# Block numbers of a graph network's list passes: read one by one, or eight at a time into registers

## The chip, the cores and the metric

The kernel runs on one core of a Trainium2 chip. The core has TensorE (matrix products), VectorE, ScalarE, GpSimd and SyncE, each with a sequencer of its own that fetches instructions, evaluates addresses in registers, waits on semaphores and hands work to its engine. The metric is the device time of one execution in microseconds; a time is the median of several runs. The profile calls the engines PE (and PEld for its weight loads), DVE, ACT, POOL and SP; a q behind the name (DVEq) is the engine's sequencer.

## What is computed

Four layers of a graph network run over 6250 nodes of 128 features and 200000 edges, each followed by a residual sum and a normalisation. Two of them, an attention layer over the destinations of the edges and one over their sources, are where the change lies. The first, cut to what matters:

```python
e = leaky_relu(a_src[src] + a_dst[dst], 0.2)
m = segment_max(e, dst)
e = exp(e - m[dst])
alpha = e / (segment_sum(e, dst)[dst] + 1e-16)
out = segment_sum(h[src] * alpha[:, :, None], dst)
```

The second computes `q[row] . k[col]` for each edge and head, a softmax over all edges with segment sums, and again a weighted segment sum of `v[col]`.

## The kernel before

Nodes are kept in 49 blocks of 128. The edges have been sorted into lists, by destination or by source, and are padded so that each *group* of 256 list entries (two columns of 128) touches the nodes of one block only. There are 832 groups in a list. A table in the on-chip memory, one row of integers, gives the block number of each group (`block_dst`, `block_src`).

A segment sum or maximum of a group is a matrix product with a one-hot matrix: VectorE compares a ramp with the local node numbers (`make_hot`, L1536), TensorE multiplies the rows of the edges by it (`multiply`, L1521 and L1523), and VectorE adds the 128 sums to the columns of the group's block in `acc` (`add`, L1546), or takes the maximum into `maxa` (`take_peaks`, L1567). To look up node values for the edges of a group, TensorE transposes the one-hot matrix (`turn`, L1489), ScalarE copies it from the accumulation banks (L1451), and TensorE multiplies it by the block's columns (`look`, L1499). `add`, `take_peaks` and `look` need the block number as an address: each reads it from the table into a register of its engine's sequencer, with `value_load` (L1542, L1563, L1495).

`pass_phase` makes such a pass. There are four of them, one after the other with barriers and other phases in between:

- "max": GpSimd gathers rows from memory by index (L1442), ScalarE and VectorE build diagonal matrices, TensorE multiplies, VectorE reduces and takes the maximum.
- "gat": SyncE loads the rows that "max" kept; VectorE runs seven stages for a group (scores, one-hot, `add`), ScalarE two, TensorE `multiply`, `look` and `turn`.
- "logit": GpSimd gathers rows, TensorE runs `look` and `turn`, VectorE forms the scores.
- "value": SyncE loads the kept rows in quarters of a ring (L1390), ScalarE sets the weights, GpSimd multiplies rows by weights (L1428), TensorE runs `multiply`, VectorE `make_hot` and `add`.

The order of work is written out by hand. `turns` gives each engine its stages with a lag in groups: for VectorE in "value", one-hot of group g, then `add` of group g - 3. The first 8 groups are unrolled; then a loop of 103 turns runs over 8 groups each, and at its end a branch (L1360) goes back to its head; the last few lagging stages are unrolled again. The engines meet through semaphores that count groups: `add` waits until TensorE has multiplied its group, `make_hot` has no wait of its own and lies ahead of it in VectorE's order, and SyncE loads a quarter anew when TensorE has multiplied what was in it.

Of the kernel before, what the change touches and what calls it, by code (L numbers as in the profile page):

```python
# [27 lines left out]
NB = -(-N // P)  # L28
# [19 lines left out]
GB = BODY // G  # L48
# [1263 lines left out]
def pass_phase(nc, k, name, which, table, row, kind):  # L1312
# [31 lines left out]
    blocks = k.block_of[which]  # L1344
# [5 lines left out]
    prod = k.wk[:, 0:2 * G * C].rearrange("p (s t c) -> p s t c", s=2, t=G)  # L1350
    qk = k.wk[:, 2 * G * C:2 * G * C + 2 * G * H2].rearrange("p (s c) -> p s c", s=2)

    def turns(eng, stages):

        for j in range(GB):
            for lag, stage in stages:
                if j >= lag:
                    stage(j - lag, 0, j - lag)
        with eng.Fori(1, IT) as i:  # L1360
            for j in range(GB):
                for lag, stage in stages:
                    stage(i * GB + j - lag, i, j - lag)
        for j in range(max(lag for lag, _ in stages)):
            for lag, stage in stages:
                if j < lag:
                    stage(NG + j - lag, IT, j - lag)

    def wait(eng, sem, count):

        if not (isinstance(count, int) and count <= 0):
            eng.wait_ge(sem, count)

    def arrived(eng, i, j):
        if from_lists:
            eng.wait_ge(loaded[ring(j) // QUARTER], i * 16 + (16 if j >= 0 else 0))
            return
        for t in range(G):
            eng.wait_ge(k.gathered[(G * j + t) % BODY], i * 16 + base + (16 if j >= 0 else 0))

    def ring(j):
        return G * (j % GB)
# [4 lines left out]
    with nc.Block() as block:  # L1387
# [6 lines left out]
        if from_lists:  # L1394
            @block.sync
            def _(sp):
                for q in range(QUARTERS):
                    load_quarter(sp, 0, q)
                with sp.Fori(1, IT) as i:
                    for q in range(QUARTERS):  # L1400

                        sp.wait_ge(matched, i * GB + (q + 1) * (QUARTER // G) - GB)
                        load_quarter(sp, i, q)
# [43 lines left out]
        def _(act):  # L1447
# [27 lines left out]
            if kind == "sum":  # L1475
                return
            turns(act, {"max": [(0, diagonals)],
                        "gat": [(3, exp_scores), (0, turn_hot)],
                        "logit": [(0, turn_hot)],
                        "value": [(0, weights)]}[kind])  # L1480

        @block.tensor
        def _(pe):
            def turn(g, i, j):

                pe.wait_ge(hot, g + 1)
                wait(pe, copied, g - 1)
                for t in range(G):
                    last = pe.transpose(tb[j % 2][:, t * P:(t + 1) * P], k.oneh[:, ring(j) + t, :],  # L1489
                                        k.ident[:, :])  # L1490
                last.then_inc(turned, 1)

            def look(g, i, j):

                b = pe.value_load(blocks[0:1, bass.ds(g, 1)], min_val=0, max_val=NB - 1)  # L1495
                pe.wait_ge(copied, g + 1)
                wait(pe, scored, g - 1)
                for t in range(G):
                    last = pe.matmul(vb[j % 2][:, t * looks:(t + 1) * looks],  # L1499
                                     k.hot_t[:, j % 2, t * P:(t + 1) * P], near[:, bass.ds(b * looks, looks)],  # L1500
                                     start=True, stop=True)
                last.then_inc(looked, 1)

            def multiply(g, i, j):

                pe.wait_ge(hot, g + 1)
                if kind == "max":
                    wait(pe, reduced, g + 1 - MAX_RING)
                else:
                    wait(pe, added, g + 1 - SUM_RING)  # L1510
                if kind == "sum":
                    arrived(pe, i, j)
                else:
                    pe.wait_ge(ready, g + 1)
                if kind == "max":
                    pe.wait_ge(ready_too, g + 1)
                for t in range(G):
                    oh = k.oneh[:, ring(j) + t, :]
                    if kind == "max":
                        rhs = diag[:, j % MAX_RING, t, :, :].rearrange("p h c -> p (h c)")  # L1520
                        last = pe.matmul(k.psum[G * (j % MAX_RING) + t][:, :], oh, rhs, start=True, stop=True)  # L1521
                    else:
                        last = pe.matmul(agg[j % SUM_RING][:, 0:width], oh, k.gat[:, ring(j) + t, 0:width],  # L1523
                                         start=(t == 0), stop=(t == G - 1))
                last.then_inc(matched, 1)

            turns(pe, {"gat": [(5, multiply), (2, look), (0, turn)],
                       "logit": [(2, look), (0, turn)],
                       "value": [(1, multiply)]}.get(kind, [(0, multiply)]))

        @block.vector
        def _(dve):
# [6 lines left out]

            def add(g, i, j):  # L1540

                b = dve.value_load(blocks[0:1, bass.ds(g, 1)], min_val=0, max_val=NB - 1)  # L1542
                dve.wait_ge(matched, g + 1)
                wait(dve, added, g)
                mine = k.acc[:, bass.ds(b * width, width)]
                dve.tensor_tensor(mine, mine, agg[j % SUM_RING][:, 0:width], ALU.add).then_inc(added, 1)  # L1546
# [13 lines left out]
                dve.tensor_reduce(peaks[:, j % 2, :], view, AX.XY, ALU.max).then_inc(reduced, 1)  # L1560

            def take_peaks(g, i, j):
                b = dve.value_load(blocks[0:1, bass.ds(g, 1)], min_val=0, max_val=NB - 1)  # L1563
                dve.wait_ge(reduced, g + 1)
                wait(dve, added, g)
                mine = k.maxa[:, bass.ds(b * H1, H1)]
                dve.tensor_tensor(mine, mine, peaks[:, j % 2, :], ALU.max).then_inc(added, 1)  # L1567
# [66 lines left out]
            elif width:  # L1634
                link(dve, dve.memset(k.acc[:, 0:NB * width], 0.0))
            turns(dve, {
                "sum": [(0, make_hot), (2, add)],
                "max": [(2, reduce_peaks), (0, make_hot), (0, diagonal), (2, take_peaks)],
                "gat": [(3, sum_scores), (4, message), (3, lean_scores), (0, make_hot), (3, lower_scores), (6, add),
                        (3, bound_scores)],  # L1640
                "logit": [(3, multiply_endpoints), (4, scale_logits), (0, make_hot), (4, cut_logits),
                          (3, sum_heads)],
                "value": [(0, make_hot), (3, add)]}[kind])

def gather_phase(nc, k, name, rows, strips, total):
# [564 lines left out]
```

## Time and profile before

| | us |
|---|---|
| median of 3 runs | 14808.11 |
| lowest, highest | 14798.45, 14813.31 |
| the profiled execution | 14804.47 |
| its span in the profile | 14802.5 |
| PE busy in the span | 11004.6 (74%) |
| DVE busy | 8733.2 (59%) |
| POOL busy | 7119.9 (48%) |
| ACT busy | 3745.4 (25%) |

The span goes from the first to the last instruction. The four passes follow each other in it: "max" from 6360 to 8510 us, "gat" from 8515 to 10306, "logit" from 10548 to 12682, "value" from 12740 to 13837. Instructions of a sequencer (register steps, branches, semaphore waits) do not count as busy time of an engine; they have rows of their own, with q behind the engine's name. A row of instructions by line reads: line, engine, operation, out<-in, shapes, count, then busy us, mean ns of one, then the idle time of the engine just before them and what ended it.
### The profile page before, as it was taken

Reading aid. Unit: us, or ns where it says so; the run is one execution under the profiler, and the core shown is the slowest. Engines: PE = TensorE matmul, PEld = TensorE weight load, DVE = VectorE, ACT = ScalarE, POOL = GpSimd, SP = SyncE. Lnnn points to the kernel's source line nnn. Section 1 sums busy time; section 2 is a strip of 40 time slices with the busy share of each in tenths; the row PEclk is TensorE's granted clock in tenths of the full one; section 3 lists DMA queues with packets and bytes.
Section 4 is the critical chain, followed back from the end, with each engine's and each line's share of the span. In section 5 each row is a group of like instructions: output and inputs, shape, how many; then the busy total and the mean of one; then the engine's idle time right before and its main releaser. Section 6 shows DMA issues by size and latency. Waiting matters only on the chain. (4 is left out here: it accounts for less than half of the span.)

```text
span 14802.5 us, 259754 instructions
## 1 busy us (share of the span) xinstructions
PE 11004.6 (74%) x44783; PEld 7803.4 (53%) x44784; DVE 8733.2 (59%) x33003; ACT 3745.4 (25%) x12262; POOL 7119.9 (48%) x7336
## 2 busy tenths in 40 slices
PE   5999985566661779667777799998477777577497
PEld 4777762466651444322222289998344444466344
DVE  7555468588886110367777666666555555666601
ACT  0222210122210000168888722222111111111100
POOL 1777777777777000067777600000377777444100
PEclk9555557555555889789999955555555555666698
DMA  0000000567774657465555622222355555433174
GB/s 26 2 2 2 2 2 17 141 194 195 202 195 114 222 204 280 145 119 107 107 107 107 93 64 63 63 63 54 100 156 156 156 156 156 88 100 100 36 272 163
DMA packets 1812383, 1676.69 MB, mean 113 GB/s; under 512 B 271444, under 2 KB 1664048, under 8 KB 1773712
## 3 DMA queue, kind: packets, MB, share of 16 engines
q1 hardware_dynamic: 1291008, 1199.97, 26.8%
q0 software_dynamic: 234960, 339.86, 11.3%
q10 hardware_dynamic: 286272, 135.29, 3.2%
q8 instruction: 49, 0.80, 0.0%
q14 instruction: 94, 0.77, 0.0%
HBM read 1160.30 MB, written 514.00 MB: 113 GB/s over the span
## 5 line engine op out<-in xcount | busy, mean ns | idle before, releaser
L1442 POOL DMA_INDIRECT acc<-tab_kv,idx x1664 | 1595.0, 959 | 2582.8 <-POOLq L2155 2058.2
L1442 POOL DMA_INDIRECT room<-tab_h,idx x1664 | 1596.1, 959 | 2118.4 <-POOLq L2155 1582.1
L1521 PE MATMUL banks<-acc,room 128*128 128x512 f32 x3328 | 1654.6, 622 | 543.2 <-ACT acc L1471 352.8
L915 POOL DMA_INDIRECT by_dst<-x,h x1568 | 1707.4, 1089 | 543.2 <-issue 477.4
L1523 PE MATMUL banks<-room 128*128 128x132 f32 (+1 forms) x6656 | 1690.0, 410 | 309.5 <-DVE room L1536 265.6
L915 POOL DMA_INDIRECT by_src<-big,h x1568 | 1680.2, 1072 | 492.5 <-issue 476.8
L1471 ACT ACTIVATE acc<-ident,room 128x128 f32<-128x128 f32 x5824 | 1759.8, 391 | 458.0 <-DMA room<-tab_h,idx 428.3
L1536 DVE TENSOR_SCALAR room<-ramp,loc 128x128 f32<-128x128 f32 x6656 | 1752.5, 309 | 23.3 <-issue 21.3
L1523 PEld LDWEIGHTS banks<-room 128*128 128x128 f32 x6656 | 1441.0, 299 | 493.8 <-DVE room L1536 191.1
L1521 PEld LDWEIGHTS banks<-acc,room 128*128 128x128 f32 x3328 | 576.9, 193 | 1620.2 <-issue 1462.0
L1489 PE MATMUL banks<-ident,room 128*128 128x128 f32 x3328 | 1092.9, 431 | 318.5 <-DVE room L1536 314.5
L1499 PE MATMUL banks<-h,room 128*128 x3328 | 1008.4, 458 | 395.2 <-ACT room L1451 285.3
L1560 DVE TENSOR_REDUCE room<-banks 128x4 f32<-128x1024 f32 x832 | 1018.9, 1225 | 453.5 <-PE banks L1521 437.5
L1212 DVE SCALAR_TENSOR_TENSOR acc<-acc,h,banks 128x128 f32<-128x128 f32 x3966 | 1092.0, 344 | 257.3 <-DMA cells<-acc 256.9
L1499 PEld LDWEIGHTS banks<-h,room 128*128 128x128 f32 x3328 | 770.7, 322 | 717.2 <-issue 716.9
L1451 ACT ACTIVATE room<-banks 128x256 f32<-128x256 f32 x1664 | 625.9, 376 | 1846.4 <-PE banks L1489 1846.2
L1683 PE MATMUL banks<-big,h 128*128 128x448 f32 x2744 | 1036.6, 541 | 17.0 <-DMA big<-cells 17.0
L597 PE MATMUL banks<-room 50*128 50x50 f32 x3136 | 1038.9, 430 | 0.0
L1546 DVE TENSOR_TENSOR acc<-acc,banks 128x132 f32 (+1 forms) x1664 | 489.2, 294 | 760.3 <-issue 584.2
L1714 DVE COPY acc<-banks 128x448 f32<-128x448 f32 x18 | 11.2, 625 | 1566.9 <-PE banks L1683 1565.4
L1607 DVE TENSOR_TENSOR room<-acc,banks 128x256 f32<-128x256 f32 x832 | 350.5, 421 | 887.3 <-DMA acc<-tab_kv,idx 809.4
L1105 PE MATMUL banks<-we2t,idx 128*128 128x8 f32 x3328 | 760.5, 358 | 141.3 <-ACT big L1145 138.7
(422 smaller groups left out, 16638.0 us busy)
## 6 DMA issues: line engine op xcount, KB each, us to landing
big<-cells SPq DMA_DIRECT2D x262, 1568.0 KB
cells<-acc SPq DMA_DIRECT2D x1985, 64.0 KB, 1.5
cells<-acc ACTq DMA_DIRECT2D x1984, 64.0 KB
head_rows<-room SPq DMA_DIRECT2D x416, 264.0 KB, 3.7
room<-head_rows SPq DMA_DIRECT2D x416, 264.0 KB, 2.9
acc<-w_rows SPq DMA_DIRECT2D x208, 512.0 KB
value_rows<-acc SPq DMA_DIRECT2D x416, 256.0 KB, 2.9
room<-value_rows SPq DMA_DIRECT2D x416, 256.0 KB, 2.9
```

The costliest lines, as they stand in the source:

```text
L597: pe.matmul(self.look_bank[g % 2][:, m % 4 * 64:m % 4 * 64 + NB1], self.turn_sb[g % 2][:, m % 4 * P:(m % 4 + 1) * P], self.tables[m % 4], ...
L915: pool.indirect_dma_start(self.target, bass.IndirectOffsetOnAxis(self.slots[:, t:t + 1], axis=0), self.rec[:, t, :], None).then_inc(self.s ...
L1212: dve.scalar_tensor_tensor(k.cells[:, c * SIDE + m, :], before, k.cell_flag[:, bass.ds(j * (2 * SUB) + s * SUB + c * SIDE + m, 1)], cell_b ...
L1442: pool.indirect_dma_start(far[:, m % BODY, 0:row], None, table, bass.IndirectOffsetOnAxis(k.idx[:, m:m + 1], axis=0)).then_inc(k.gathered[ ...
L1471: last = act.activation(diag[:, j % MAX_RING, t, hd, :], k.ident[:, :], ACT.Copy, scale=k.gat[:, ring(j) + t, C + hd:C + hd + 1])
L1489: last = pe.transpose(tb[j % 2][:, t * P:(t + 1) * P], k.oneh[:, ring(j) + t, :], k.ident[:, :])
L1499: last = pe.matmul(vb[j % 2][:, t * looks:(t + 1) * looks], k.hot_t[:, j % 2, t * P:(t + 1) * P], near[:, bass.ds(b * looks, looks)], star ...
L1521: last = pe.matmul(k.psum[G * (j % MAX_RING) + t][:, :], oh, rhs, start=True, stop=True)
L1523: last = pe.matmul(agg[j % SUM_RING][:, 0:width], oh, k.gat[:, ring(j) + t, 0:width], start=(t == 0), stop=(t == G - 1))
L1536: last = dve.tensor_scalar(k.oneh[:, ring(j) + t, :], k.ramp[:, :], k.loc[:, bass.ds(i * BODY + G * j + t, 1)], None, ALU.is_equal)
L1560: dve.tensor_reduce(peaks[:, j % 2, :], view, AX.XY, ALU.max).then_inc(reduced, 1)
L1683: pe.matmul(k.psum[b][:, 0:WID], rows[:, src, :], strips[m % ring][:, b * WID:(b + 1) * WID], start=(src == 0), stop=(src == NB - 1)).then ...
```

## The change

Inside the loop of a pass, the block numbers of a turn's eight groups are read at the loop's head with one instruction, into eight registers, and the stages use those; the table's offset is the stage's lag (`reads`). The unrolled groups ahead of the loop and behind it still read one number each. All these reads now leave out the check of the number's bounds at run time.

```diff
--- before.py
+++ after.py
@@ -1350,17 +1350,34 @@
     prod = k.wk[:, 0:2 * G * C].rearrange("p (s t c) -> p s t c", s=2, t=G)
     qk = k.wk[:, 2 * G * C:2 * G * C + 2 * G * H2].rearrange("p (s c) -> p s c", s=2)
 
-    def turns(eng, stages):
-
-
+    numbered = {}
+
+    def read_blocks(eng, at, count):
+
+        _, values = nc.values_load_multi_w_load_instructions(
+            blocks[0:1, bass.ds(at, count)], engines=[eng.engine], min_val=0, max_val=NB - 1,
+            skip_runtime_bounds_check_because="the table holds block numbers clamped to the last block")
+        return values
+
+    def block_number(eng, g, j):
+
+        values, lag = numbered[eng.engine]
+        return values[j + lag] if values else read_blocks(eng, g, 1)[0]
+
+    def turns(eng, stages, reads=None):
+
+        numbered[eng.engine] = (None, reads)
         for j in range(GB):
             for lag, stage in stages:
                 if j >= lag:
                     stage(j - lag, 0, j - lag)
         with eng.Fori(1, IT) as i:
+            if reads is not None:
+                numbered[eng.engine] = (read_blocks(eng, i * GB - reads, GB), reads)
             for j in range(GB):
                 for lag, stage in stages:
                     stage(i * GB + j - lag, i, j - lag)
+        numbered[eng.engine] = (None, reads)
         for j in range(max(lag for lag, _ in stages)):
             for lag, stage in stages:
                 if j < lag:
@@ -1492,7 +1509,7 @@
 
             def look(g, i, j):
 
-                b = pe.value_load(blocks[0:1, bass.ds(g, 1)], min_val=0, max_val=NB - 1)
+                b = block_number(pe, g, j)
                 pe.wait_ge(copied, g + 1)
                 wait(pe, scored, g - 1)
                 for t in range(G):
@@ -1526,7 +1543,8 @@
 
             turns(pe, {"gat": [(5, multiply), (2, look), (0, turn)],
                        "logit": [(2, look), (0, turn)],
-                       "value": [(1, multiply)]}.get(kind, [(0, multiply)]))
+                       "value": [(1, multiply)]}.get(kind, [(0, multiply)]),
+                  reads={"gat": 2, "logit": 2}.get(kind))
 
         @block.vector
         def _(dve):
@@ -1539,7 +1557,7 @@
 
             def add(g, i, j):
 
-                b = dve.value_load(blocks[0:1, bass.ds(g, 1)], min_val=0, max_val=NB - 1)
+                b = block_number(dve, g, j)
                 dve.wait_ge(matched, g + 1)
                 wait(dve, added, g)
                 mine = k.acc[:, bass.ds(b * width, width)]
@@ -1560,7 +1578,7 @@
                 dve.tensor_reduce(peaks[:, j % 2, :], view, AX.XY, ALU.max).then_inc(reduced, 1)
 
             def take_peaks(g, i, j):
-                b = dve.value_load(blocks[0:1, bass.ds(g, 1)], min_val=0, max_val=NB - 1)
+                b = block_number(dve, g, j)
                 dve.wait_ge(reduced, g + 1)
                 wait(dve, added, g)
                 mine = k.maxa[:, bass.ds(b * H1, H1)]
@@ -1640,7 +1658,8 @@
                         (3, bound_scores)],
                 "logit": [(3, multiply_endpoints), (4, scale_logits), (0, make_hot), (4, cut_logits),
                           (3, sum_heads)],
-                "value": [(0, make_hot), (3, add)]}[kind])
+                "value": [(0, make_hot), (3, add)]}[kind],
+                reads={"max": 2, "gat": 6, "value": 3}.get(kind))
 
 
 def gather_phase(nc, k, name, rows, strips, total):
```

In the built program the loop of "value" on VectorE reads, from its head to the addition of the first group (ISA is a step in registers; in the rows of the profile it is FUSED_REGOPS or, the last of the pair behind the load, SEQ_ASSERT), before:

```order
L1360 ISA
L1536 TENSOR_SCALAR room<-ramp,loc 128x128
L1536 ISA
L1536 TENSOR_SCALAR room<-ramp,loc 128x128
L1542 ISA
L1542 TENSOR_LOAD block_src
L1542 ISA x2
L1543 REGISTER_ALU
L1546 ISA
L1546 TENSOR_TENSOR acc<-acc,banks 128x136
```

and now:

```order
L1374 ISA
L1357 TENSOR_LOAD block_src
L1554 ISA
L1554 TENSOR_SCALAR room<-ramp,loc 128x128
L1554 ISA
L1554 TENSOR_SCALAR room<-ramp,loc 128x128
L1561 REGISTER_ALU
L1564 ISA
L1564 TENSOR_TENSOR acc<-acc,banks 128x136
```

The read went from between the one-hots and the addition of each group to the head of the turn; the seven groups behind it have the rows from L1554 on alone.

On TensorE, the head of the loop of "gat" (`multiply` of one group, then `look` of another; `nodev` holds the node values), before:

```order
L1360 ISA
L1372 REGISTER_ALU
L1523 MATMUL banks<-room 128x132 x2
L1495 ISA
L1495 TENSOR_LOAD block_dst
L1495 ISA x2
L1496 REGISTER_ALU
L1372 REGISTER_ALU
L1499 ISA
L1499 MATMUL banks<-nodev,room 128x8 x2
```

and now:

```order
L1374 ISA
L1357 TENSOR_LOAD block_dst
L1523 REGISTER_ALU
L1389 REGISTER_ALU
L1540 MATMUL banks<-room 128x132 x2
L1513 REGISTER_ALU
L1389 REGISTER_ALU
L1516 ISA
L1516 MATMUL banks<-nodev,room 128x8 x2
```

Here the read stood behind the multiplication of each group, and stands now ahead of the first one of the turn.

## Rows read from the trace of the kernel before

**Rows 1.** By stretches: us, engines busy (instructions), TensorE clock, DMA share, GB/s.

```profile
6360.00:8510.00 2150.00, 1654.60 (x3328) 576.90 (x3328) 1603.78 (x4165) 1761.46 (x5826) 1593.71 (x1662) 0.98 0.54 105
8515.00:10306.00 1791.00, 1721.85 (x8320) 1636.51 (x8320) 1233.36 (x6656) 401.94 (x1664) 0.00 (x0) 0.56 0.26 62
10548.00:12682.00 2134.00, 1486.89 (x4991) 1016.71 (x4990) 1246.41 (x5819) 320.80 (x832) 1594.58 (x1664) 0.50 0.56 153
12740.00:13837.00 1097.00, 818.63 (x3328) 669.03 (x3328) 727.70 (x2499) 179.58 (x825) 503.88 (x832) 0.67 0.34 99
```

**Rows 2.** Instruction groups: busy us, mean ns, idle before, releasers; "gat", then "value".

```profile
L1546 DVE TENSOR_TENSOR acc<-acc,banks 128x132 f32 x831 | 243.0, 292 | 414.2 <-issue 413.3 <-DVE acc L1546 0.5 <-PE banks L1523 0.3
...
L1546 DVE TENSOR_TENSOR acc<-acc,banks 128x136 f32 x832 | 245.9, 296 | 345.6 <-issue 170.9 <-PE banks L1523 165.7 <-DVE acc L1546 1.8
```

**Rows 3.** Sequencer of VectorE at L1542 in "value": count, ns min/median/max, starts.

```profile
L1542 DVEq FUSED_REGOPS  x1646: 53/190/190, 12750.6 to 13829.5; - x183
L1542 DVEq TENSOR_LOAD <-block_src x824: 298/303/320, 12750.3 to 13829.2; - x165
L1542 DVEq SEQ_ASSERT  x824: 23/23/33, 12750.8 to 13829.7; - x165
```

**Rows 4.** Waits of GpSimd, us, times, longest: "max", then "logit".

```profile
POOL room L1442 <- issue: 501.8, 1550, 8.0
...
POOL acc L1442 <- issue: 501.0, 1598, 8.0
```

**Rows 5.** Loop branches of VectorE, with first and last start: "gat", then "value".

```profile
L1360 DVEq COMPARE_BRANCH  x103: 50/56/74, 8546.4 to 10296.9; - x103
...
L1360 DVEq COMPARE_BRANCH  x102: 56/56/74, 12762.6 to 13822.2; - x102
```

**Rows 6.** Register reads elsewhere: eight numbers (L990), one number (L1046).

```profile
L990 SPq TENSOR_LOAD <-acc x248: 522/596/827, 2602.0 to 4634.9; - x124
L990 ACTq TENSOR_LOAD <-acc x248: 538/558/986, 2719.7 to 4635.0; - x124
...
L1046 SPq TENSOR_LOAD <-acc x1: 452/452/452, 4642.1 to 4642.1; - x1
```

**Rows 7.** Timeline of VectorE in "value": start us, us, instruction.

```profile
13300.62 0.30 DVE L1546 TENSOR_TENSOR acc<-acc,banks 128x136 f32 x1 [0.27 <-issue]
13300.83 0.48 DVE L1536 TENSOR_SCALAR room<-ramp,loc 128x128 f32<-128x128 f32 x2
...
13308.08 0.30 DVE L1546 TENSOR_TENSOR acc<-acc,banks 128x136 f32 x1 [0.18 <-issue]
13308.61 0.29 DVE L1536 TENSOR_SCALAR room<-ramp,loc 128x128 f32<-128x128 f32 x1 [0.23 <-issue]
```

**Rows 8.** L1536 in "value" (mean; min/median/max) and GpSimd's multiplication.

```profile
L1536 DVE TENSOR_SCALAR room<-ramp,loc 128x128 f32<-128x128 f32 x1664 | 540.4, 364 | 22.5 <-issue 21.3
...
L1536 DVE TENSOR_SCALAR room<-ramp,loc x1664: 272/282/741, 12745.8 to 13831.7; 128x128 f32<-128x128 f32 x185
...
L1428 POOL TENSOR_TENSOR room<-room 128x256 f32<-128x256 f32 x832 | 503.9, 627 | 656.4 <-DMA room<-value_rows 572.5 <-ACT room L1460 83.9
```

**Rows 9.** Kept rows in "value": SyncE queue's wait; DMA issues, KB, us to landing.

```profile
SPq L1390 <- PE banks L1523: 794.5, 404, 3.5
...
room<-value_rows SPq DMA_DIRECT2D x414, 256.0 KB, 2.9
```

**Rows 10.** Timeline of TensorE in "gat" at 1.2 GHz, one group and the next.

```profile
9207.09 1.09 PE L1523 MATMUL banks<-room 128*128 128x132 f32 x4
9207.97 0.86 PE L1499 MATMUL banks<-nodev,room 128*128 x4
...
9209.14 1.09 PE L1523 MATMUL banks<-room 128*128 128x132 f32 x4
```

**Rows 11.** By stretches, two neighbouring ones in "gat".

```profile
9170.00:9220.00 50.00, 50.00 (x234) 48.45 (x235) 34.14 (x186) 11.09 (x46) 0.00 (x0) 0.50 0.27 65
9220.00:9270.00 50.00, 44.28 (x234) 39.87 (x233) 34.48 (x187) 11.28 (x48) 0.00 (x0) 0.70 0.26 60
```

## The prediction

> **What bounds the kernel now.** I read the table by stretches first: the four pass stretches, in the order of the rows "max", "gat", "logit" and "value", hold 7172 us of the span, and only they use the changed lines [rows 1]. Next come the groups of instructions with their idle time. Before the instruction that adds a group (L1546) VectorE sits idle with the releaser "issue", 413.3 us in "gat" and 170.9 us in "value", where another 165.7 us are put down to TensorE [rows 2]. "Issue" means that the engine waited for nothing but its own sequencer. The sequencer's rows say what it does there [rows 3]: an address step of 53 ns, a TENSOR_LOAD of 303 ns, a bounds step of 190 ns (FUSED_REGOPS has both kinds) and an assertion of 23 ns, 569 ns for each group, between one addition and the next.
>
> In "max" and "logit" the reader should look at GpSimd instead: 1594 us busy plus 502 us of its own issue fill 2096 of 2150 us, and the same 2096 of 2134 us [rows 1, 4]. What VectorE or TensorE's sequencer saves there, nobody was waiting for. So the argument is about "gat" and "value". A turn of their loops does 8 groups. From the first to the last branch a turn takes (10296.9-8546.4)/102 = 17.16 us in "gat" and (13822.2-12762.6)/101 = 10.49 us in "value" [rows 5]; 103 turns are 1768 and 1080 us, nearly the whole passes.
>
> **The change part by part.** *Removed*: per group and engine one read with its address step, bounds step and assertion. *Added*: one read of eight numbers at the head of each turn, on VectorE in "max", "gat" and "value", on TensorE in "gat" and "logit". *Moved*: no engine instruction and no DMA. No wait is added, but behind the new read stands the whole turn of its engine.
>
> *Price of a read of eight.* No row has one on these two engines. SyncE and ScalarE make reads of eight in another phase, 596 and 558 ns; a read of one on SyncE took 452 ns [rows 6]. Eight cost there some 1.3 times one. The ends for VectorE and TensorE are 0.30 us (as one register) and 2.42 us (8 x 303 ns); I take 0.56 us, ScalarE's row, since it is the same operation with the same count. The Trainium skill, Runtime: NRT & Kernel Launch, section Instruction fetch mechanics, says that register loads cost about 200 ns a register even in bulk, and says it of loads from HBM; for eight that makes an estimate of 1.6 us, against which the rows of eight speak.
>
> *"value", VectorE.* Without the reads the sequencer has less to do than the engine, so the engine's own pace counts. From the addition to the next one-hot instruction (L1536) 0.21 us pass; a pair of L1536 spans 0.48 us of which the second takes 0.28, so each fills a slot of 0.20 [rows 7, 8]. That is 0.21 + 2 x 0.20 = 0.61 us a group. On top, L1536 has a median of 282 ns and a mean of 364 [rows 8]: some wait while GpSimd multiplies, 2 x 0.082 = 0.17 us a group. GpSimd is busy 503.9 of 1097 us [rows 1], and in a turn of 7.7 instead of 10.49 us its share rises by a third or more; I raise the loss to 0.23. Eight groups: 8 x 0.84 = 6.7 us. The branch adds 13308.61 - 13308.08 - 0.21 = 0.32 us [rows 7], the read 0.56: 7.6 us.
>
> *"value", TensorE and the loads.* At 1.2 GHz the four records of a group's `multiply` in "gat", 132 columns wide, take 0.88 us from start to start [rows 10]; with 136 columns 0.91, so 7.25 us a turn, a little under VectorE. The two are so near that they will sometimes hold each other up: I take 7.7 us. A quarter of kept rows lands 2.9 us after its issue, and SyncE's queue now waits 794.5 us for TensorE to release the buffer [rows 9]; landing, two multiplications of GpSimd (2 x 0.63 [rows 8]) and two groups of TensorE (2 x 0.91) make 6.0 us, under 7.7, so the loads stay hidden. Gain: (10.49 - 7.7) x 103 = 287 us. Ends: 7.3 us (TensorE alone, 329 us) and 8.4 us (twice today's loss in L1536, 215 us).
>
> *"gat".* VectorE loses the idle time before L1546, 413.3/831 = 0.50 us a group: 17.16 - 8 x 0.50 + 0.56 = 13.7 us. But TensorE is just behind. At 1.2 GHz its group takes 2.05 us with no pause [rows 10], 16.4 us a turn. Its read at the head lies partly beside the transposes queued ahead of it; I add 0.2 us (ends 0 and 0.56): 16.6 us. The mean granted clock of the pass is 0.56 of full speed [rows 1], so 2.4 GHz is granted (0.56 - 0.50)/0.50 = 12% of the time and 1.2 GHz otherwise; in two neighbouring stretches the same 234 operations took 50 us at 0.50 and at 0.70 [rows 11], so that now VectorE sets the pace at either level. Afterwards the pace differs. With TensorE held up less I take a share of 20%: 0.8 x 16.6 + 0.2 x 13.7 = 16.0 us. Gain: 1.13 x 103 = 116 us. Ends: 58 us (1.2 GHz throughout), 200 us (half and half).
>
> *The rest.* In "max" and "logit" nothing, covered by GpSimd; were that cover gone, each pass would show its read with 103 x 0.56 = 58 us. Outside the loops 40 single reads lose bounds step and assertion, 0.2 us each, 24 of them in "gat" and "value": 4 us.
>
> *Sum.* 287 + 116 + 4 = 407 us. The span of 14802.5 us becomes 14395.5; the profiled execution took 14804.47 us, 2.0 more than its span, and the median 14808.11 lies 3.6 above that: 14401 us.
>
> **The rivals.** *The shared port in "value".* If at the closer pace one of each pair of L1536 waits as long as the longest does now, 741 ns against 282 [rows 8], a group costs 0.61 + 0.46 = 1.07 us and a turn 8 x 1.07 + 0.32 + 0.56 = 9.4 us, a gain of 112 us; with 58 in "gat" and the 4 that is 174 us: 14634 us. For it: GpSimd's share rises. Against: today only the smaller part is stretched, as the median shows, and GpSimd pauses for its loads. The Trainium skill, SBUF — State Buffer, section Who interferes with whom, says that VectorE and GpSimd share a port pair that one holds exclusively for a whole instruction while the other blocks; by that rule such waits are whole instructions long, and the trace agrees with its 741 ns.
>
> *The clock.* If TensorE, less held up, is granted 2.4 GHz through all of "gat", the turn is VectorE's 13.7 us: 352 us there, 643 in all: 14165 us. For it: TensorE stands ready at either level. Against: in the stretch at 0.50 TensorE is busy without a pause already, and was not granted more.
>
> *Eight reads in one.* If the eight numbers are served as eight reads, each with its address step, the head of a turn costs 8 x (303 + 53) = 2.85 us on both engines. The gain of 2.79 + 1.13 = 3.92 us for a turn of each pass shrinks by 2 x (2.85 - 0.56) to -0.66: 68 us slower, less the 4: 14872 us. It decides from 0.56 + 3.92/2 = 2.5 us on. For it: the change only bundles reads. Against: the rows of eight. With the 1.6 us of the skill's page, Runtime: NRT & Kernel Launch, the same sum gives 3.92 - 2.08 = 1.84 us, 194 us in all: 14614 us.
>
> **How the numbers follow.** Forecast 70%, with a range of its own from 14275 to 14531 (the ends of both passes); shared port 12%; clock 8%; a read of 1.6 us 5%; eight reads 5%. The range of 14200 to 14640 leaves out the clock, the eight reads and a few tails. A difference of 0.2% (30 us) is about what a measurement of this kernel can tell from none. Faster by more than that: 0.94; within it: 0.02; slower: 0.04, the eight reads.
>
> **What would show it.** The idle time of L1546 put down to "issue" falls from 413.3 and 170.9 us to under 100 in all. The new TENSOR_LOAD lasts 0.3 to 0.6 us. Branches come 7.3 to 8.4 us apart in "value" and 15.2 to 16.6 in "gat", where VectorE's idle time moves to waits for TensorE. "max" and "logit" stay within 1%. The forecast is wrong if the read of eight lasts over 1 us, if L1536 grows past a mean of 0.45 us, or if the granted clock of "gat" goes above 0.75.

## The result and the profile after

The changed kernel takes 14610.23 us (median of 6 runs, 14593.70 to 14617.84) beside 14803.28 us for the kernel before (6 runs): a ratio of 0.987, with an interval of 0.9858 to 0.9883. It is 193 us faster; the forecast was 407 us. The time lies inside the range of 14200 to 14640 us, but less than half of the gain came. The profiled execution of the changed kernel took 14573.71 us, with a span of 14571.9.

Lines have moved: the addition L1546 is now L1564, the one-hot L1536 is L1554, TensorE's `multiply` L1523 is L1540, its looks L1499 are L1516, the loop's branch L1360 is L1374, and the new read is L1357. The stretches after, in the order "max", "gat", "logit", "value" (columns as in [rows 1]):

```profile
6330.00:8480.00 2150.00, 1650.27 (x3328) 581.05 (x3328) 1573.56 (x4165) 1754.08 (x5826) 1592.16 (x1663) 0.98 0.54 105
8480.00:10265.00 1785.00, 1512.68 (x8320) 1464.46 (x8320) 1122.04 (x6659) 477.69 (x1665) 0.00 (x0) 0.65 0.26 63
10500.00:12640.00 2140.00, 1365.26 (x4992) 967.77 (x4992) 1249.49 (x5827) 318.74 (x832) 1590.69 (x1664) 0.56 0.56 153
12690.00:13612.00 922.00, 609.88 (x3335) 541.65 (x3335) 718.40 (x2500) 179.23 (x826) 501.91 (x832) 0.84 0.41 118
```

Nearly the whole gain is in "value", 1097 us before and 922 now. The loop's branches, "gat" and then "value" (the view of [rows 5]), give it by the turn:

```profile
L1374 DVEq COMPARE_BRANCH  x103: 50/56/74, 8515.4 to 10254.2; - x103
...
L1374 DVEq COMPARE_BRANCH  x103: 50/56/74, 12710.5 to 13605.7; - x103
```

A turn of "value" takes (13605.7 - 12710.5)/102 = 8.78 us, where 10.49 were and 7.7 were forecast; a turn of "gat" takes 17.05 us, where 17.16 were and 16.0 were forecast. Times 103 that is 177 and 12 us of gain; "max" and "logit" give 8 more.

What the reader should see first is that the idle time before the addition has gone as forecast. These are the groups of VectorE, "gat" and then "value" (columns as in [rows 2]):

```profile
L1564 DVE TENSOR_TENSOR acc<-acc,banks 128x132 f32 x832 | 238.9, 287 | 2.6 <-issue 1.2 <-PE banks L1540 1.0 <-DVE acc L1564 0.3
L1595 DVE TENSOR_TENSOR room<-room,banks 128x8 f32<-128x8 f32 x832 | 135.7, 163 | 656.4 <-PE banks L1516 383.5 <-issue 251.0 <-DVE room L1612 10.5
...
L1554 DVE TENSOR_SCALAR room<-ramp,loc 128x128 f32<-128x128 f32 x1664 | 592.0, 396 | 193.4 <-issue 193.3
L1564 DVE TENSOR_TENSOR acc<-acc,banks 128x136 f32 x832 | 237.3, 285 | 7.3 <-PE banks L1540 4.8 <-DVE acc L1564 0.3
```

Of the 413.3 and 170.9 us of "issue" before the addition [rows 2] 1.2 and none are left. But new "issue" stands elsewhere: 251.0 us before L1595 and 193.3 us before L1554. The waits tell how often (us in total, times, longest), VectorE and TensorE in "gat", then both in "value":

```profile
DVE room L1595 <- issue: 251.0, 103, 2.5
...
PE banks L1540 <- issue: 214.9, 103, 2.4
...
PE banks L1540 <- DVE acc L1564: 291.2, 244, 2.8
...
DVE room L1554 <- issue: 193.3, 103, 2.1
```

103 times is once a turn. In "gat" both engines stand still for 2.1 to 2.4 us a turn, in "value" VectorE for 1.88 us, and TensorE waits for it. The new read's own rows name the culprit:

```profile
L1357 DVEq TENSOR_LOAD <-block_dst x222: 299/1847/2464, 6339.5 to 10260.9; - x111
L1357 PEldq TENSOR_LOAD <-block_dst x111: 298/1934/1954, 8487.6 to 10255.2; - x111
L1357 PEldq TENSOR_LOAD <-block_src x111: 299/2479/2623, 10502.6 to 12621.2; - x111
L1357 DVEq TENSOR_LOAD <-block_src x111: 298/1848/1867, 12696.1 to 13606.9; - x111
```

The least of each row (298 ns) is a read of one number outside the loops, the median a read of eight: 1.85 us on VectorE, 1.93 us on TensorE in "gat", 2.48 in "logit". ScalarE and SyncE need 0.56 and 0.60 us for eight [rows 6]. The timeline of VectorE in "value" shows where it stands (start us, us, instruction, idle before):

```profile
13007.22 0.28 DVE L1564 TENSOR_TENSOR acc<-acc,banks 128x136 f32 x1
13009.16 0.75 DVE L1554 TENSOR_SCALAR room<-ramp,loc 128x128 f32<-128x128 f32 x2 [1.66 <-issue]
13009.83 0.28 DVE L1564 TENSOR_TENSOR acc<-acc,banks 128x136 f32 x1
```

Between the last addition of a turn and the first one-hot of the next VectorE has nothing to do: its sequencer is busy with the read, which starts at 13007.2 and takes 1.86 us.

### The profile page after: what moved, and what is told of

Same layout as the page of the kernel before. It is cut to its first block and busy times, and to the rows that moved or that the text cites. A ratio compares the mean times of both kernels' runs of the same rounds, so it can differ in the third digit from the quotient of the medians.

```text
span 14571.9 us, 244224 instructions
## 1 busy us (share of the span) xinstructions
PE 10454.0 (72%) x44783; PEld 7456.9 (51%) x44784; DVE 8571.7 (59%) x33003; ACT 3805.9 (26%) x12262; POOL 7080.0 (49%) x7336
## 5 line engine op out<-in xcount | busy, mean ns | idle before, releaser
L1554 DVE TENSOR_SCALAR room<-ramp,loc 128x128 f32<-128x128 f32 x6656 | 1801.6, 316 | 194.2 <-issue 193.3
L1540 PE MATMUL banks<-room 128*128 128x132 f32 (+1 forms) x6656 | 1416.3, 366 | 553.1 <-DVE acc L1564 291.2
L1540 PEld LDWEIGHTS banks<-room 128*128 128x128 f32 x6656 | 1250.2, 266 | 647.3 <-DVE acc L1564 343.1
L1506 PE MATMUL banks<-ident,room 128*128 128x128 f32 x3328 | 1009.8, 402 | 493.7 <-DVE room L1554 491.7
L1516 PE MATMUL banks<-h,room 128*128 x3328 | 937.6, 433 | 347.5 <-DVE room L1631 240.9
L1702 PE MATMUL banks<-big,h 128*128 128x448 f32 x2744 | 1035.5, 541 | 17.2 <-DMA big<-cells 17.2
L1516 PEld LDWEIGHTS banks<-h,room 128*128 128x128 f32 x3328 | 731.6, 306 | 604.5 <-issue 603.9
L1506 PEld LDWEIGHTS banks<-ident,room 128*128 128x128 f32 x3328 | 577.9, 222 | 655.5 <-DVE room L1554 646.0
```

Of the source, the lines that this page charges most:

```text
L1516: last = pe.matmul(vb[j % 2][:, t * looks:(t + 1) * looks], k.hot_t[:, j % 2, t * P:(t + 1) * P], near[:, bass.ds(b * looks, looks)], star ...
L1554: last = dve.tensor_scalar(k.oneh[:, ring(j) + t, :], k.ramp[:, :], k.loc[:, bass.ds(i * BODY + G * j + t, 1)], None, ALU.is_equal)
L1702: pe.matmul(k.psum[b][:, 0:WID], rows[:, src, :], strips[m % ring][:, b * WID:(b + 1) * WID], start=(src == 0), stop=(src == NB - 1)).then ...
```

## The experiments

Theory: the read of eight is served about one number at a time, some 0.22 us each, and stands exposed at the head of a turn; the rest of the forecast holds. Rivals: what was freed went to the shared port or the clock; and, on why ScalarE and SyncE read eight in 0.56 us, the engine or the place in the list.

**Two runs that measured nothing (e1, e3).** In e1_probe reads were added whose results nobody uses, in e3_twice the read at the head was written twice (the edit shown).

```diff
+                read_blocks(eng, i * GB - reads, GB)
                 numbered[eng.engine] = (read_blocks(eng, i * GB - reads, GB), reads)
```

> The changed kernel with reads added ahead of the loop of "value", on every engine, four rounds of them: one, two, four and eight numbers from place 16 of the list, then eight from places 18, 19, 20 and 22. Theory (a read is served about one register at a time): on VectorE and TensorE one number takes 0.30 us, two 0.5, four 0.95, eight 1.85, and the place in the list makes no difference to that. Why ScalarE and SyncE read eight in 0.56 us in this kernel has two answers. If it is the engine, they show 0.56 us at all five places. If it is the place (their reads begin at a multiple of eight numbers, those of the passes do not), then VectorE and TensorE show 0.56 us at 16 and 1.85 at 18, 19 and 22, and so do ScalarE and SyncE. Rival (the read is not slow in itself, it is slowed by what runs beside it in the loops): all engines show about 0.56 us for eight ahead of the loop, where little else runs.

> The read of eight at the head of each turn is done twice. Theory: "value" 8.78 + 1.85 = 10.6 us a turn, "gat" 17.05 + 1.9 = 18.9, "max" and "logit" unchanged since their heads are not waited for; 103 x 3.75 = 390 us more than the changed kernel, 15000 us, ratio 1.013 to the kernel before. Rival (port or clock): a second read of the same words hides beside the rest or costs no more than 0.56 us: at most 115 us more, 14610 to 14725 us.

The first line of the page of the changed kernel, and of these two:

```profile
span 14571.9 us, 244224 instructions
```

```profile
span 14603.0 us, 244224 instructions
```

```profile
span 14618.8 us, 244224 instructions
```

The counts are the same: reads without a user are left away when the program is built, and both runs are the changed kernel once more (e3_twice: ratio 0.9869, 0.9853 to 0.9886). Neither tells the theories apart. e6 does it with reads that are used.

**No read in the loop (e2).**

```diff
+        if reads is not None:
+            numbered[eng.engine] = (read_blocks(eng, 0, GB), reads)
         with eng.Fori(1, IT) as i:
-            if reads is not None:
-                numbered[eng.engine] = (read_blocks(eng, i * GB - reads, GB), reads)
```

> The eight registers are filled once ahead of each loop and not in it, so the block numbers of later turns are not read (that part of the work is left out). Theory (the read of eight, 1.85 to 1.93 us, stands exposed at the head of each turn): "value" falls from 8.78 to about 7.3 us a turn, "gat" from 17.05 to 15.3 to 16.0, together 103 x (1.48 + 1.05 to 1.75) = 260 to 330 us less than the changed kernel: 14280 to 14350 us, ratio 0.965 to 0.97 to the kernel before. Rival (what was freed is given back by the shared port of VectorE and GpSimd or by TensorE's clock, whatever the read takes): within 60 us of the changed kernel, 14550 to 14610 us, ratio 0.983 to 0.987.

Measured: 14104.96 us, ratio 0.9548 (0.9528 to 0.9568). The branches, "gat" and "value", and two stretches of 100 us in "gat":

```profile
L1376 DVEq COMPARE_BRANCH  x103: 50/56/74, 8487.9 to 9941.5; - x103
...
L1376 DVEq COMPARE_BRANCH  x103: 50/56/74, 12393.0 to 13128.2; - x103
```

```profile
8488.00:8588.00 100.00, 81.16 (x642) 73.53 (x640) 89.84 (x513) 33.43 (x129) 0.00 (x0) 1.00 0.36 87
9688.00:9788.00 100.00, 100.00 (x489) 100.00 (x488) 64.33 (x389) 28.75 (x98) 0.00 (x0) 0.50 0.27 66
```

"value" takes 7.21 us a turn (7.3 expected), so the read was the 1.57 us above it. "gat" takes 14.25 us, below what was expected: the read cost 2.8 us a turn there, more than its own 1.93. The two stretches show where the rest comes from. At a granted clock of 0.50 TensorE is busy without a pause and does 489 matmuls, at 80 a turn (8320 in 104 turns) 16.4 us a turn; at 1.00 it does 642, 12.5 us a turn. Without the read 2.4 GHz was granted more often: 0.74 in the mean of the loop, or 48% of the time, and 0.65, or 30%, in the changed kernel. By these paces a turn is 0.52 x 16.4 + 0.48 x 12.5 = 14.5 us here, and 0.7 x 16.4 + 0.3 x 12.5 + 1.93 = 17.2 us there (measured 14.25 and 17.05). The rival (within 60 us of the changed kernel) is out: what was lost hangs on the read.

**Two reads of eight (e6)**, both used: the even groups take their numbers from the first, the odd ones from the second.

```diff
+                even = read_blocks(eng, i * GB - reads, GB)
+                odd = read_blocks(eng, i * GB - reads + 1, GB)
+                numbered[eng.engine] = ([(odd[n - 1] if n % 2 else even[n]) for n in range(GB)], reads)
-                numbered[eng.engine] = (read_blocks(eng, i * GB - reads, GB), reads)
```

> Two reads of eight at the head of each turn, the second one number further on; the even groups take their numbers from the first, the odd ones from the second (so that neither is left away when the program is built; in e3_twice the second read was). Theory (each stands exposed): "value" 8.78 + 1.85 = 10.6 us a turn, "gat" 17.05 + 1.9 to 2.8 = 18.9 to 19.9; 103 x (3.75 to 4.65) = 390 to 480 us more than the changed kernel, 15000 to 15090 us, ratio 1.014 to 1.020. Rival (a second read of much the same words hides): at most 115 us more, 14610 to 14725 us.

Measured: 15195.11 us, ratio 1.0289 (1.0272 to 1.0306). "value" 10.25 us a turn, "gat" 19.63, and, which no theory expected, "max" 22.32 instead of 20.55. There the cover of GpSimd hides one read and not two: in the loop of "max" GpSimd waits 243.8 us for TensorE, where it waited 32.3 in the changed kernel. The sum is 103 x (1.47 + 2.58 + 1.77) = 600 us, where 585 were measured. In "value" each read adds about 1.5 of its 1.85 us, the first as the second. That fits the shared port: the one-hot's mean is 426 ns with no read in the loop, 396 with one and 336 with two, and with 16 of them a turn the first pause saves 0.48 us and the second 0.96; no run tried that by itself.

**Single reads without the bounds check (e4)**: the other half of the change alone.

```diff
-                  reads={"gat": 2, "logit": 2}.get(kind))
+                  reads=None)
-                reads={"max": 2, "gat": 6, "value": 3}.get(kind))
+                reads=None)
```

> One half of the change alone: the bounds check goes, but each group reads its own block number as before, nothing eight at a time. Theory (eight reads of one cost no more than one of eight that stands exposed): in "value" VectorE's sequencer is left with 10.49 - 8 x 0.283 (bounds test and its branch) = 8.2 us a turn, in "gat" TensorE's goes to about 16.1; together 103 x (0.55 + 0.95) = 155 us less than the changed kernel, 14455 us, ratio 0.977. Rival (reading eight at a time is what gave the gain, and port or clock ate the rest): between the changed kernel and the kernel before, 14650 to 14750 us.

Measured: 14409.81 us, ratio 0.9745 (0.9729 to 0.9761); "value" 8.26, "gat" 15.97 us a turn. The bounds check alone was worth twice what the whole change gave. Reading eight at a time made the kernel slower than reading one at a time.

**Single reads on TensorE only (e7).** The first of the two edits above.

> TensorE reads one number a group without the bounds check, VectorE eight at a time as in the changed kernel. If the two reads of "gat" stand beside each other at the head of a turn, and VectorE's alone sets it: 17.0 us a turn, no gain, 14590 to 14615 us, ratio 0.985 to 0.988. If TensorE's read is the one that sets it: "gat" goes to the 15.97 us that single reads on both engines gave, 103 x 1.08 = 111 us less, 14500 us, ratio 0.9795. "value" stays at 8.78 and "logit" at 20.4 in both.

Measured: 14492.67 us, ratio 0.9799 (0.9776 to 0.9823); "gat" 16.03 us a turn, "value" 8.87. So without TensorE's read of eight the turn of "gat" is that of e4. But VectorE's read doesn't lie beside it at no cost. Once a turn TensorE waits 1.3 us for VectorE's first one-hot (waits in "gat"):

```profile
PE banks L1506 <- DVE room L1554: 133.4, 102, 1.7
```

In e4 such waits are 48.4 us in all. At the paces of e2 the granted clock makes up for it: 0.68 here and 0.60 in e4 are 17% more of the time at 2.4 GHz, 0.17 x (16.4 - 12.5) = 0.7 us a turn, beside 0.8 us that these waits cost more.

**Reads of two numbers (e8)**, in every second group.

```diff
-            if reads is not None:
-                numbered[eng.engine] = (read_blocks(eng, i * GB - reads, GB), reads)
             for j in range(GB):
+                if reads is not None and j % 2 == 0:
+                    numbered[eng.engine] = (read_blocks(eng, i * GB + j - reads, 2), reads - j)
```

> Reads of two numbers, four in a turn, on both engines. Theory (0.30 us for the first number, 0.22 for each further one, so 0.52 us): the sequencer's work for two groups is 2 x 0.356 - 0.573 = 0.14 us less than with single reads, "value" 8.26 - 4 x 0.14 = 7.7 us a turn where the queue of VectorE covers a read of 0.52 us, 8.6 where it covers no more than the 0.23 us that it covers of single reads (8 x (0.356 - 0.23) = 1.05 = 8.26 - 7.21). 14350 to 14470 us, ratio 0.970 to 0.9785.

```profile
L1357 PEldq TENSOR_LOAD <-block_dst x420: 298/537/565, 8482.6 to 10134.2; - x140
...
L1357 DVEq TENSOR_LOAD <-block_src x420: 297/524/543, 12570.0 to 13422.4; - x140
```

Measured: 14405.47 us, ratio 0.9753 (0.9737 to 0.9769), as single reads; "value" 8.20, between the two that were expected, and "gat" 15.94. A read of two takes 0.52 us on VectorE in "value" and 0.54 on TensorE, of one 0.30: with the 1.85 us for eight, each number beyond the first costs 0.22 us.

**The place of the read (e5).** ScalarE's and SyncE's reads of eight begin at multiples of eight numbers, from a place at a multiple of 64 bytes. Those of the passes begin 2, 3 or 6 numbers before one, in lists that begin at bytes 122336 and 125696 of their partition, multiples of 32.

```diff
-                numbered[eng.engine] = (read_blocks(eng, i * GB - reads, GB), reads)
+                numbered[eng.engine] = (read_blocks(eng, i * GB - GB, GB), reads)
```

> The read of eight at the head of each turn begins at a multiple of eight numbers (the list itself begins at a multiple of 32 bytes, as do the places that ScalarE and SyncE read in 0.56 us), instead of 2, 3 or 6 before one. The block numbers used are those of other groups then; nothing is left out. If the price hangs on the place: 0.56 us a read on VectorE and TensorE, "value" 8.78 - 1.29 = 7.5 us a turn, "gat" between 14.25 (without a read) and 17.05, by the share of the read about 15.1 to 15.7; 14270 to 14340 us, ratio 0.965 to 0.970 to the kernel before. If it hangs on the engine: 1.85 and 1.93 us as in the changed kernel, 14590 to 14630 us, ratio 0.985 to 0.989.

```profile
L1357 DVEq TENSOR_LOAD <-block_dst x222: 299/598/1153, 6385.0 to 10109.7; - x111
L1357 PEldq TENSOR_LOAD <-block_dst x111: 297/591/614, 8525.4 to 10103.7; - x111
L1357 PEldq TENSOR_LOAD <-block_src x111: 298/591/634, 10351.7 to 12468.7; - x111
L1357 DVEq TENSOR_LOAD <-block_src x111: 299/598/620, 12543.0 to 13336.9; - x111
```

Measured: 14278.56 us, ratio 0.9652 (0.9625 to 0.9678). On the same engine, line and list the read of eight takes 0.60 instead of 1.85 us, and 0.59 instead of 2.48 on TensorE in "logit". It is the place, not the engine. "value" falls to 7.63 us a turn, "gat" to 15.20.

**Where the step lies (e10).**

```diff
+                if eng.engine == mybir.EngineType.PE:
+                    first, second = (read_blocks(eng, i * GB - 4 * s, 4) for s in (1, 0))
+                    numbered[eng.engine] = (first + second, reads)
+                else:
+                    numbered[eng.engine] = (read_blocks(eng, i * GB - 4, GB), reads)
```

> Where the step of the price lies. VectorE reads eight numbers from four before a multiple of eight (16 bytes off one of 32), TensorE reads two times four, from four before a multiple of eight and from it. The block numbers used are those of other groups. If places at multiples of 16 bytes are enough: 0.6 us for VectorE's eight and about 0.4 us for TensorE's four, with "value" at 7.6 us a turn. If it takes the whole eight from a multiple of 32: 1.85 us for VectorE's eight, 0.95 us for TensorE's four (0.30 + 3 x 0.22), with "value" at 8.8.

```profile
L1357 DVEq TENSOR_LOAD <-block_dst x222: 298/598/1121, 6358.7 to 10055.4; - x111
L1357 PEldq TENSOR_LOAD <-block_dst x214: 298/330/501, 8497.3 to 10049.7; - x107
```

A multiple of 16 bytes is enough: eight from there take 0.60 us, four take 0.33, hardly more than one (0.30). For two numbers it does nothing: of TensorE's reads of two in "gat" (e8) every second one begins at such a place, and their median is 548 ns there and 534 off it. The only run took 14241.89 us, with 7.61 and 14.95 us a turn.

**With the right block numbers (e9).** The lists are laid so that the exposed reads begin at such places; "dst6" is filled as "dst" is, and VectorE reads from it in "gat".

```diff
+    roomy = {name: sb("block_" + name, [1, NG + 8], I32) for name in ("dst", "dst6", "src")}
+    k.block_of = {name: roomy[name][0:1, at:at + NG + 1] for name, at in (("dst", 2), ("dst6", 6), ("src", 3))}
```

> The changed kernel with the lists laid so that each exposed read of eight begins at a multiple of 32 bytes, and with the right block numbers: the list by destination begins two numbers into its room, a second copy of it six numbers (for VectorE in "gat"), the list by source three. Only TensorE's read in "logit" stays off such a place. Theory (the place sets the price of a read): 0.60 us a read, "value" 7.6 us a turn, "gat" 15.2, "max" and "logit" 20.4 to 20.5; with 1 to 3 us for the copy 14270 to 14290 us, ratio 0.964 to 0.968. Rival (e5_aligned was fast since its block numbers were those of other groups): 14590 us or more, ratio over 0.98.

```profile
L1363 DVEq TENSOR_LOAD <-block_dst x222: 298/597/1062, 6373.4 to 10090.0; - x111
L1363 PEldq TENSOR_LOAD <-block_dst x111: 297/591/614, 8510.2 to 10083.9; - x111
L1363 PEldq TENSOR_LOAD <-block_src x111: 301/2502/2662, 10331.2 to 12445.5; - x111
L1363 DVEq TENSOR_LOAD <-block_src x111: 299/599/620, 12520.4 to 13313.0; - x111
```

Measured: 14257.95 us, ratio 0.9646 (0.9633 to 0.9659); "value" 7.62, "gat" 15.19. The gain is 2.7 times that of the change as it was made. The third row is the one read left off its place: it still takes 2.50 us, and "logit" (20.37 us a turn) doesn't notice.

**Fours (e11).** Four numbers at a time, in the first and the fifth group of a turn, and the lists two and three numbers into their rooms.

```diff
+                if reads is not None and j % 4 == 0:
+                    numbered[eng.engine] = (read_blocks(eng, i * GB + j - reads, 4), reads - j)
```

> A version meant to beat both: four numbers at a time, read in the first and in the fifth group of a turn, with the lists laid two (by destination) and three (by source) numbers into their rooms, so that every exposed read begins at a multiple of 16 bytes. The block numbers are the right ones. From e10_sixteen a read of four takes 0.33 us there. A read of eight at a turn's head cost "value" 1.57 us of its 1.85, so some 0.28 us of each read is covered: 2 x 0.05 us a turn is left, "value" 7.2 to 7.4 us; "gat" between 14.25 (without a read) and 15.2 (0.60 us at the head), taken 14.5 to 14.9; 14130 to 14220 us, ratio 0.956 to 0.962. If the covered part is there once a turn and not once a read, it is no better than e9_lists: 14250 us, 0.9646.

Measured: 14273.47 us, ratio 0.9639 (0.9621 to 0.9657). "value" came as expected, 7.34 us a turn. "gat" did not: 15.80, and the whole missed its 14130 to 14220 us. The loop of "gat" as one stretch, here and then in e9_lists:

```profile
8509.00:10120.00 1611.00, 1561.79 (x8157) 1537.66 (x8156) 1089.46 (x6528) 474.00 (x1632) 0.00 (x0) 0.57 0.28 68
```

```profile
8533.00:10082.00 1549.00, 1423.88 (x8155) 1372.53 (x8155) 1103.41 (x6527) 464.52 (x1632) 0.00 (x0) 0.67 0.29 71
```

With the reads spread over the turn TensorE hardly pauses (busy 1562 of 1611 us), but its mean granted clock was 0.57 instead of 0.67: more of the loop ran at 1.2 GHz, and what the reads gave back went into slower matmuls. By the paces of e2 a turn without pauses is 0.85 x 16.4 + 0.15 x 12.5 = 15.8 us, as measured.

**The parts together (e12).** Fours in "value" on VectorE; in "gat" the reads at the head, eight on VectorE and two times four on TensorE. The rest is as in e11_fours.

> The best of the parts, with the right block numbers: VectorE reads four in the first and in the fifth group of a turn in "value" (e11_fours: 7.34 us a turn), and eight at the head of a turn in "max" and "gat"; TensorE reads two times four at the head of a turn (e10_sixteen: "gat" 14.95 us a turn); every exposed read begins at a multiple of 16 bytes. If the place of the reads in the turn is why "gat" took 15.8 us in e11_fours: 14.95 to 15.2 here, 14190 to 14225 us in all, ratio 0.960 to 0.963. If it was only that TensorE was granted a lower clock in that run (0.58 in "gat" against 0.67 in e9_lists), it may come out either way, between 15.0 and 15.8: up to 14270 us, 0.9645.

```profile
8521.00:10053.00 1532.00, 1369.45 (x8161) 1316.74 (x8162) 1096.25 (x6529) 464.90 (x1633) 0.00 (x0) 0.70 0.30 72
```

Measured: 14235.95 us, ratio 0.9635 (0.9619 to 0.9652), a little over the 14190 to 14225 us; "value" 7.30, "gat" 15.02, at a clock of 0.70. The turns are the best of all kernels that read the right numbers, but by the intervals e9, e11 and e12 can't be told apart in time. All three beat the changed kernel and the one before.

The turns of VectorE side by side (first to last branch over 102), with the mean granted clock of the loop of "gat":

| kernel | "gat" us | clock | "value" us | ratio |
|---|---|---|---|---|
| before | 17.16 | 0.56 | 10.49 | 1 |
| changed | 17.05 | 0.65 | 8.78 | 0.987 |
| e6 two reads of eight | 19.63 | 0.59 | 10.25 | 1.029 |
| e7 single on TensorE | 16.03 | 0.68 | 8.87 | 0.980 |
| e8 two at a time | 15.94 | 0.61 | 8.20 | 0.975 |
| e4 single | 15.97 | 0.60 | 8.26 | 0.9745 |
| e5 eight, aligned | 15.20 | 0.66 | 7.63 | 0.965 |
| e9 eight, right numbers | 15.19 | 0.67 | 7.62 | 0.9646 |
| e10 eight and fours (one run) | 14.95 | 0.71 | 7.61 | 0.963 |
| e11 fours, spread | 15.80 | 0.57 | 7.34 | 0.964 |
| e12 mixed | 15.02 | 0.70 | 7.30 | 0.9635 |
| e2 no read | 14.25 | 0.74 | 7.21 | 0.955 |

## Why the prediction was wrong, point by point

**The price of a read of eight** is the step that failed. Of the missing gain some 110 us are in "value" and 104 in "gat". The prediction took 0.56 us "since it is the same operation with the same count"; it was 1.85 on VectorE and 1.93 on TensorE. The rows it was read from [rows 6] are right, and they are of reads of the same count; what they don't show is that those reads begin at multiples of 32 bytes and these do not. e5 moved the place alone, and 0.60 us came out; so it did with the right block numbers in e9. The upper end of the price, 2.42 us, held it, and the condition named for a wrong forecast (a read of over 1 us) is the one that came true. The rival with a read of 1.6 us gave 14614 us, 4 us from the measured time; it had been given 5%. That it came so near is partly luck: its price was 0.25 to 0.33 us too low, and what made up for that was in no term of it, the 0.28 us of the read that "value" covers and the more frequent 2.4 GHz in "gat". The time lies in the wide range since that took in this rival and the 14634 us of the shared port; the forecast's own 14275 to 14531 us does not hold it. The Trainium skill, Runtime: NRT & Kernel Launch, section Instruction fetch mechanics, has some 200 ns a register even in bulk, for loads from HBM: the 0.22 us a further number in e8 and the changed kernel agree with it, the 0.33 us for four at a multiple of 16 bytes (e10) do not.

**"value", VectorE**: right but for that price in the changed kernel. 8 x 0.84 + 0.32 + 1.85 = 8.9 us, measured 8.78. The mean of L1554 was to be 0.282 + 0.23/2 = 0.397 us, and is 396 ns. With a read of 0.60 us (e9) the forecast's 7.6 us became 7.62, but there two misses cancel, which is luck. The one-hot's row in "value" of e9:

```profile
L1560 DVE TENSOR_SCALAR room<-ramp,loc 128x128 f32<-128x128 f32 x1664 | 643.4, 426 | 32.9 <-issue 31.0
```

Its mean of 426 ns is a loss of 0.29 us a group, not 0.23, or 0.5 us more a turn; and the idle time at the head is 31.0/103 = 0.30 us, where 0.32 for the branch and 0.60 for the read would stand. The end of 8.4 us comes to 8.5 by its own terms (8 x 0.95 + 0.32 + 0.56).

**"gat"**: two things were missed beside the price. "Its read at the head lies partly beside the transposes queued ahead of it" was wrong: TensorE stands still for 214.9/103 = 2.09 us a turn, more than the read. And the share of 2.4 GHz was taken as 20%; the 0.65 of the stretch is 30%. With these, 0.7 x (16.4 + 1.93) + 0.3 x (13.7 - 0.56 + 1.85) = 17.3 us, measured 17.05. TensorE's 16.4 us a turn at 1.2 GHz was right (e2: 489 matmuls in 100 us). At the forecast's own price (e9, 0.60 us) "gat" took 15.19 us and not 16.0, so that this term was 0.8 us a turn too cautious: 2.4 GHz was granted 34% of the time, and a turn there can take 12.5 us (e2). These two make 0.66 x (16.4 + 0.6) + 0.34 x (12.5 + 0.6) = 15.7 us; the last 0.5 us are not explained.

**"max" and "logit"** were to stay within 1%: 20.55 us a turn after 20.58, and 20.41 after 20.46. Right, and a read of 2.48 us in "logit" is hidden too. e6 shows where the cover of "max" ends.

**The idle time before the addition** was to fall under 100 us in all, and fell to 1.2. That it would turn into waits for TensorE holds for 383.5 us before L1595 in "gat"; 251.0 us there and 193.3 us in "value" are the read.

**The rivals**: the shared port did not take the gain (L1554's mean is 396 ns, and 426 where nothing holds VectorE up; both are under the 450 named). Its condition did come true there: one-hots over 0.4 us are 411 of 1664 in "value" before, 632 in the changed kernel and 826 in e2, about one of each pair, and every one of these ends 0.08 to 0.09 us after a multiplication of GpSimd has ended. So a wait lasts to the end of the multiplication, not for the whole of its 0.62 us; it is 0.30 us in the mean of e2, where the rival took the 0.46 of the longest. The clock was not 2.4 GHz throughout. Eight reads in one, at 2.85 us, was too dear by 1 us: a further number costs 0.22 us, not the 0.356 of a read with its address step.

## What to carry to other kernels

A count is not all of an operation's form: before a row of another phase is taken as a price, compare where its operand begins as well, and give a doubtful price more than 5% of the chance. Reads of four or eight numbers into registers should begin at a multiple of 16 bytes, which a list two or three numbers into its room gives without more work (e11); reads of two gain nothing there. Off such a place several single reads spread over the loop, where a good part of them is covered, beat one long read at its head (e4). An edit with two halves is worth two runs: here the removed bounds check earned 2.6% and the bulk read took half of it back.

## What the runs showed that was not expected

A read's price steps with its place: eight numbers 1.85 us off a multiple of 16 bytes and 0.60 us on one, four 1.00 us (TensorE in "logit", e11) and 0.33 us. One number costs 0.30 us, and two some 0.53 us on either. So it is as if four numbers from such a place were served in one step; other counts there, three or five, were not run.

In "gat" the granted clock was lower where TensorE paused less. Where the reads are spread over the turn (e4, e8, e11) the loop got 0.57 to 0.61; where one of either engine stands at the head of the turn and TensorE pauses there (e5, e7, e9, e10, e12 and the changed kernel) 0.65 to 0.71. So e11, with less reading exposed than e9, was 0.6 us a turn slower there. The pattern stands in nine runs, but e6 breaks it: TensorE paused longest there, 3.9 us a turn, and the loop got 0.59. No run changed the pauses alone, and with no read at all e2 got 0.74. Why the clock was granted so stays open.
